# Two to eight further columns on the first linear matmul, and three steps moved between engines, in a graph attention kernel

## The chip, the cores and the metric

One Trainium2 chip, one of its cores. The metric is device time in microseconds, from the first to the last instruction of one execution with what the device spends around them. The kernel before takes 975.26 us, the median of three runs (974.92 to 975.65).

## The reference

32 batches, each with 256 rows of 384 features and a 256 x 256 matrix of zeros and ones, go through two layers of masked attention, then a residual and a layer norm:

```python
adj_tri = jnp.triu(adj, k=1)
diag_mask = jnp.triu(adj, k=0) - adj_tri
for l in range(L):
    m_left = jnp.einsum('bsh,oh->bso', h, W_left[l])
    m_right = jnp.einsum('bsh,oh->bso', h, W_right[l])
    u_left = jnp.einsum('bih,bjh->bij', h, m_left) / temper
    u_right = jnp.einsum('bih,bjh->bij', h, m_right) / temper
    u = u_left * adj_tri + u_left * diag_mask + u_right * jnp.swapaxes(adj_tri, 1, 2)
    delta_exp_u = jnp.exp(u) * adj
    attention = delta_exp_u / (jnp.sum(delta_exp_u, axis=2, keepdims=True) + 1e-10)
    h_lin = jnp.einsum('bsh,oh->bso', h, W_lin[l]) + b_lin[l]
    ctx = jnp.matmul(attention, h_lin)
    h = jax.nn.relu(_layer_norm(ctx, ln_a[l], ln_b[l]))
return _layernorm(x + h)
```

## The kernel before

The work is cut into 64 slots: eight quads of four batches (streams), each batch once per layer. A slot is a quad and a phase from 0 to 7; `layer` is phase // 4, `stream` is phase % 4, and `half` is phase % 2, the half of the double buffers that a slot uses, so an even slot has half 0. All is unrolled, every engine runs its own list in order, and semaphores order them.

Each fp32 operand of a matmul is split into an upper half "hi" in fp32r and a lower half "lo" that is the rest, and a product takes three passes: hi x hi, lo x hi, hi x lo. So most values are first cast ("hi", on ScalarE mostly) and then subtracted ("lo", on VectorE or GpSimd, called POOL).

TensorE's slot (`slot` at L514) has these stages: `project` blocks 0 and 1 (36 matmuls of 256 columns, L451, into the banks `both`), the `context` of the slot before (12, L504), `project` block 2 (18, L451, into `proj`), `linear` (18, L463) and two times `scores`, each with 9 matmuls for the last third of the linear (L478) and 9 for the scores (L484). `project` makes g = h W, `linear` and L478 make h W_lin, and the context multiplies the weights p by it. The loaded operand of `project` is the weight and h streams; in `linear` and `scores` h is loaded and the weight or g streams.

`FURTHER` is a number of columns by layer, (0, 2). In `project` the first matmul of block 0 streams that many columns more than the 256 that are needed. They land in columns that later matmuls write anew.

Around that, one slot's chain is: `mask_scores` on VectorE (masked, L807 and L811), `exponent` on ScalarE (expd, L619), then `weigh` on VectorE: for each of two blocks the product with adj (L820), the cast to pt_hi (L825) and the rest pt_lo (L827). The context waits for pt_lo and for hl_lo, which POOL makes (L1024). g of each block goes from its bank through `take_g` on ScalarE (wt_g_hi, L609) to `split_g` on VectorE (wt_g_lo, L792); block i of the linear waits for g_lo of block i, the scores for all three. h of the next slot is turned by VectorE (`transpose_h`, L763), cast by `take_h` on ScalarE (ht_hi, L591; in the second layer six passes, L593 and L595) and split by `split_h` on VectorE (ht_lo, L775). `copy_mask` (L602, L604) on ScalarE makes part of the mask in layer 0. The outputs of a slot of layer 1 are finished two slots later: `measure`, `out_variance` (out_var, L882) and `out_scalars` (out_shift, L896) on VectorE, out_inv on POOL (L1019) between them, and POOL's adds of c_row (L1043) and of the residual.

`project` of the next slot waits until masked of a block has been read from its bank (L807) and until ht_hi and ht_lo are there.

Of the kernel before, what the change touches and what calls it, by code (L numbers as in the profile page):

```python
# [66 lines left out]
def build(nc, x, adj, w_left, w_right, w_lin, b_lin, ln_a, ln_b, out):  # L67
# [11 lines left out]
    TILE = 32  # L79
    QUARTERS = P // TILE  # L80
    LINE = 64
    FURTHER = (0, 2)
    ROW = L * H + 2 * S
    DDOF = (H / (H - 1.0)) ** 0.5

    with ExitStack() as ctx:
# [321 lines left out]
        def _(pe):  # L408
# [13 lines left out]
            def project(s, c):  # L422
# [7 lines left out]
                for w, side in ((wr, 0), (wl, 1)):  # L430
                    if c == 0 and s.first_quad and s.phase == STREAMS:
                        pe.wait_ge(w_hi_ready, (2 + side + 1) * NH)
                        pe.wait_ge(w_lo_ready, (2 + side + 1) * NH)
                    if is_first(s):
                        pe.wait_ge(w_hi_ready, 2 * c + side + 1)
                    at = side * S


                    steps = [(k, a, b) for k in range(NH) for a, b in PASSES]
                    if is_first(s) and c == 0:  # L440
                        steps = [(k, a, b) for a, b in PASSES for k in range(NH)]
                    for step, (k, a, b) in enumerate(steps):
                        if is_first(s) and c == 0 and side == 0 and a == "hi":
                            pe.wait_ge(ht_hi_ready if b == "hi" else ht_lo_ready, k + 1)
                        if is_first(s) and a == "lo":
                            pe.wait_ge(w_lo_ready, 2 * c + side + 1)
                        if step == 0 and side == 0 and not is_first(s):
                            wide = S + FURTHER[s.layer] if c == 0 else S
                        else:
                            wide = S  # L450
                        last = nc.tensor.matmul(proj[c][:, at:at + wide], w[a][:, s.layer, k, c, :],  # L451
                                                turned(ht[b], s)[:, k * S:k * S + wide],
                                                start=(step == 0), stop=(step == len(steps) - 1))
                last.then_inc(g_done, 1)

            def linear(s, i):

                pe.wait_ge(g_lo_ready, s.done(NH, i + 1))
                if i == 0 and s.first_quad and s.stream == 0:
                    pe.wait_ge(wt_lo_ready, NH * (s.layer + 1))  # L460
                for k in range(NH):
                    for a, b in PASSES:
                        nc.tensor.matmul(proj[i][:, 0:S], ht[a][:, s.half, k, i * P:(i + 1) * P],  # L463
                                         wt[b][:, s.layer, k, 0:S],
                                         start=(k == 0 and a == b), stop=(k == NH - 1 and b == "lo"))

            def third_columns(s, part, k, j):
# [97 lines left out]
        def _(act):  # L565
# [50 lines left out]
            def exponent(s, j):  # L616
# [2 lines left out]
                nc.scalar.activation(expd[:, j, :], masked[:, j, j * P:j * P + S], ACT.Exp,  # L619
                                     scale=1.0 / TEMPER).then_inc(exp_ready, 1)  # L620

            def normalise(s):
                act.wait_ge(shift_ready, s.done_layer(1, 1))
                act.wait_ge(stored[s.stream], s.done_own(16, 0))
# [43 lines left out]
            def last_slot(s):  # L668
                prev, before = s.shift(-1), s.shift(-2)
                exponent(prev, 1)  # L670
                take_g(s, 0)
                rectify(before)
                take_g(s, 1)
# [8 lines left out]
            def slot(s):  # L682
# [2 lines left out]
                prev, before, nxt = s.shift(-1), s.shift(-2), s.shift(1)  # L685
                if exists(prev):
                    exponent(prev, 1)
                take_g(s, 0)
                if outputs(before):
                    rectify(before)  # L690
# [3 lines left out]
                if exists(nxt):  # L694
                    if s.first_quad and nxt.phase == STREAMS:
                        act.wait_ge(rows_loaded, 5 * 16)
                    take_h(nxt)
                if s.layer == 0 and not is_first(s):
                    copy_mask(s)
                if s.first_quad and 1 <= s.phase <= 2:  # L700
                    take_w(1, s.phase - 1)
                take_g(s, 2)
                if is_first(s):
                    copy_mask(s)
                if s.first_quad and 1 <= s.phase <= NH:
                    take_lin(1, (s.phase - 1,))
# [24 lines left out]

            def last():
                exponent(LAST, 1)
                for i in range(NS):
                    sum_block(LAST.shift(-1), i)
                finish(LAST.shift(-2))
# [10 lines left out]
        def _(dve):  # L747
# [64 lines left out]

            def weigh(s):
                for j in range(NS):
                    weigh_block(s, j)
                    split_p_block(s, j)

            def weigh_block(s, j):
                dve.wait_ge(exp_ready, s.done(NS, j + 1))
                nc.vector.tensor_tensor(expd[:, j], expd[:, j], adj_t[:, s.stream, j], ALU.mult).then_inc(weighed_ready, 1)  # L820

            def split_p_block(s, j):
                dve.wait_ge(weighed_ready, s.done(NS, j + 1))
                dve.wait_ge(ctx_done, s.done(NS, 0))
                nc.vector.tensor_copy(pt["hi"][:, j], expd[:, j]).then_inc(p_hi_ready, 1)  # L825
                dve.wait_ge(p_hi_ready, s.done(NS, j + 1))
                nc.vector.tensor_tensor(pt["lo"][:, j], expd[:, j], pt["hi"][:, j].bitcast(F32),  # L827
                                        ALU.subtract).then_inc(p_lo_ready, 1)

            def split_hl_late(s, i):  # L830
                dve.wait_ge(hl_hi_ready, s.done(NS, i + 1))
# [99 lines left out]
            def slot(s):  # L931
# [21 lines left out]
                if s.first_quad and 1 <= s.phase <= 2:  # L953
                    split_w(1, s.phase - 1)
                split_g(s, 2)
                if is_first(s):
                    transpose_adj(s)
                if outputs(before):
# [8 lines left out]
                add_bias(s, 0)  # L967
                if outputs(before):
                    out_scalars(before)
                split_h(nxt)  # L970
                mask_scores(s, 0)
                add_bias(s, 1)

# [143 lines left out]
```

## Time and profile before

| | before |
|---|---|
| median of three runs | 975.26 us (974.92 to 975.65) |
| the profiled execution | 975.41 us |
| its span, first to last instruction | 973.7 us |
| TensorE busy | 955.6 us, 98% |
| VectorE busy | 821.3 us, 84% |
| ScalarE busy | 522.7 us, 54% |
| GpSimd (POOL) busy | 387.0 us, 40% |

A busy TensorE is one that has a matmul in flight: matmuls overlap, so the share doesn't say how closely they follow each other. That is read from the time between starts, or from how long a counted stage takes in the chain of work. The chain is followed back from the last instruction to what released each step; where TensorE waits for nothing the chain runs along it, stage by stage, and where it waits the chain leaves for the engine that released it.

### The profile page before, as it was taken

To read this page: it belongs to the slowest core of one execution; us is meant where nothing else is said; L and a number is where in the kernel's file an instruction comes from. 1 tells how busy PE (TensorE), PEld (TensorE's weight loads), DVE (VectorE), ACT (ScalarE), POOL (GpSimd) and SP (SyncE) were. 2 spreads that over 40 slices of the span, in tenths; PEclk is the share of its full clock that TensorE was granted. 3 is DMA by queue.
4 is the path that set the end of the run, shared out by engine and by line. 5 is a ranking of instruction groups with operands and counts; after the bars stand their busy time and mean duration, and the time that the engine had idled before them with its cause. 6 is when DMAs were issued, how large, how long until landed. Compare 5 with 4: busy or idle time off the path is not lost.

```text
span 973.7 us, 21203 instructions
## 1 busy us (share of the span) xinstructions
PE 955.6 (98%) x7729; PEld 948.6 (97%) x7729; DVE 821.3 (84%) x1877; ACT 522.7 (54%) x1089; POOL 387.0 (40%) x423
## 2 busy tenths in 40 slices
PE   9999999999999999999999999999999999999994
PEld 8999999999999999999999999999999999999994
DVE  5887998879987899878998789978899788987796
ACT  4545654555545555456554565545655555554564
POOL 2222464225632355323563245522555225642242
PEclk9999999999999999999999999999999999999997
DMA  8743344233451334522444324532246232453101
GB/s 176 193 109 71 73 102 121 50 71 71 104 132 45 65 88 93 130 55 50 105 100 107 67 39 104 142 68 64 58 94 146 71 64 59 104 135 67 33 18 48
DMA packets 305463, 85.00 MB, mean 87 GB/s; under 512 B 268240, under 2 KB 305360, under 8 KB 305360
## 3 DMA queue, kind: packets, MB, share of 16 engines
q1 hardware_dynamic: 304016, 82.87, 37.8%
q8 instruction: 61, 1.00, 0.4%
q10 hardware_dynamic: 1344, 0.79, 0.3%
q14 instruction: 42, 0.34, 0.1%
HBM read 58.46 MB, written 25.17 MB: 86 GB/s over the span
## 4 chain that ended last, share of the span: by engine, by line
PE 86%; DVE 6%; issue 2%; ACT 2%; SPq 1%; DMA 1%; POOL 0%; POOLq 0%; DVEq 0%
PE both L451 23%; PE both L478 14%; PE both L484 14%; PE ctx_ps L504 12%; PE both L463 12%; PE proj L451 11%; DVE wt_g_lo L792 1%; DVE expd L820 1%; DVE h_t L763 1%; ACT h_t L595 1%; ACT ht_hi L593 1%; SPq L309 1%; DVE pt_hi L825 1%; DVE masked L807 1%; DVE adj_t L768 1%
## 5 line engine op out<-in xcount | busy, mean ns | idle before, releaser
L1024 POOL TENSOR_TENSOR hl_lo<-hl_full,hl_hi 128x384 fp32r<-128x384 f32 x127 | 150.5, 1185 | 215.1 <-ACT hl_hi L614 215.1
L614 ACT CAST hl_hi<-hl_full 128x384 fp32r<-128x384 f32 x128 | 65.8, 514 | 121.5 <-DVE hl_full L798 118.4
L609 ACT CAST wt_g_hi<-both 128x512 fp32r<-128x512 f32 x128 | 75.2, 588 | 86.5 <-PE both L451 84.0
L798 DVE TENSOR_TENSOR hl_full<-both,b_row 128x384 f32<-128x384 f32 x128 | 70.5, 550 | 55.6 <-PE both L478 54.6
L619 ACT ACTIVATE expd<-masked 128x256 f32<-128x256 f32 x128 | 53.6, 419 | 115.8 <-DVE masked L811 115.8
L478 PE MATMUL both<-wt_g_hi,ht_hi 128*128 128x256 f32 x384 | 109.5, 285 | 2.9 <-DVE wt_g_lo L792 2.1
L463 PE MATMUL both<-wt_g_hi,ht_hi 128*128 128x256 f32 x384 | 108.1, 282 | 0.0
L463 PE MATMUL both<-wt_g_hi,ht_lo 128*128 128x256 f32 x384 | 107.9, 281 | 0.0
L463 PE MATMUL both<-wt_g_lo,ht_hi 128*128 128x256 f32 x384 | 107.7, 281 | 0.0
L484 PE MATMUL both<-wt_g_lo,ht_hi 128*128 128x256 f32 x384 | 107.7, 280 | 0.0
L478 PE MATMUL both<-wt_g_lo,ht_hi 128*128 128x256 f32 x384 | 107.6, 280 | 0.0
L484 PE MATMUL both<-wt_g_hi,ht_hi 128*128 128x256 f32 x384 | 107.6, 280 | 0.0
L484 PE MATMUL both<-wt_g_hi,ht_lo 128*128 128x256 f32 x384 | 107.6, 280 | 0.0
L478 PE MATMUL both<-wt_g_hi,ht_lo 128*128 128x256 f32 x384 | 107.6, 280 | 0.0
L451 PE MATMUL both<-ht_hi,wr_hi 128*128 128x256 f32 (+1 forms) x384 | 107.5, 281 | 0.0
L1015 POOL TENSOR_TENSOR std<-moments,half 128x2 f32<-128x2 f32 x64 | 44.6, 696 | 157.6 <-DVE moments L843 157.6
L451 PE MATMUL both<-ht_hi,wr_lo 128*128 128x256 f32 x384 | 106.7, 279 | 0.0
L451 PE MATMUL both<-ht_lo,wr_hi 128*128 128x256 f32 x384 | 106.7, 279 | 0.0
L451 PE MATMUL both<-ht_lo,wl_hi 128*128 128x256 f32 x384 | 106.6, 278 | 0.0
L451 PE MATMUL both<-ht_hi,wl_hi 128*128 128x256 f32 x384 | 106.5, 278 | 0.0
L451 PE MATMUL both<-ht_hi,wl_lo 128*128 128x256 f32 x384 | 106.5, 278 | 0.0
L1050 POOL TENSOR_TENSOR zy<-zy,x_res 128x384 f32<-128x384 f32 x60 | 59.9, 1020 | 69.8 <-DVE pt_lo L827 69.8
(130 smaller groups left out, 3361.7 us busy)
## 6 DMA issues: line engine op xcount, KB each, us to landing
x_res<-in_x SPq DMA_DIRECT2D x32, 384.0 KB, 3.9
z_rows<-zy SPq DMA_DIRECT2D x32, 384.0 KB, 2.4
tiles<-z_rows SPq DMA_DIRECT2D x128, 96.0 KB, 3.1
tiles<-in_x SPq DMA_DIRECT2D x124, 96.0 KB, 3.2
out<-zy SPq DMA_DIRECT2D x31, 384.0 KB, 2.7
adj_tiles<-in_adj SPq DMA_DIRECT2D x128, 64.0 KB, 2.6
adj_stage<-in_adj SPq DMA_DIRECT2D x32, 256.0 KB, 3.1
w_stage<-in_L_gnn_W_lin SPq DMA_DIRECT2D x2, 576.0 KB, 6.3
```

The lines of the kernel that those rows point to most:

```text
L451: last = nc.tensor.matmul(proj[c][:, at:at + wide], w[a][:, s.layer, k, c, :], turned(ht[b], s)[:, k * S:k * S + wide], start=(step == 0), ...
L463: nc.tensor.matmul(proj[i][:, 0:S], ht[a][:, s.half, k, i * P:(i + 1) * P], wt[b][:, s.layer, k, 0:S], start=(k == 0 and a == b), stop=(k ...
L478: last = nc.tensor.matmul(proj[j][:, S:2 * S].rearrange("p (n r) -> p n r", n=2), ht[a][:, s.half, k, j * P:(j + 1) * P], third_columns(s, ...
L484: last = nc.tensor.matmul(score[j], ht[a][:, s.half, k, j * P:(j + 1) * P], g[b][:, k, (j + 1) * P:(j + 3) * P], start=(k == 0 and a == b) ...
L504: last = nc.tensor.matmul(ctx_ps[:, i, 0:wide], pt[a][:, j, i * P:(i + 1) * P], hl[b][:, j, 0:wide], start=(j == 0 and a == b), stop=(j == ...
L609: nc.scalar.copy(g["hi"][:, c, :], proj[c][:, :]).then_inc(g_hi_ready, 1)
L614: nc.scalar.copy(hl["hi"][:, i, 0:H], hl_full[:, i, :]).then_inc(hl_hi_ready, 1)
L619: nc.scalar.activation(expd[:, j, :], masked[:, j, j * P:j * P + S], ACT.Exp, scale=1.0 / TEMPER).then_inc(exp_ready, 1)
L798: nc.vector.tensor_tensor(hl_full[:, i, :], proj[i][:, 0:H], b_row[:, s.layer, :], ALU.add).then_inc(hl_full_ready, 1)
L1015: nc.gpsimd.tensor_tensor(std[:, :], moments[:, :, 1], half[:, :], ALU.pow).then_inc(std_ready, 1)
L1024: nc.gpsimd.tensor_tensor(hl["lo"][:, i, 0:H], hl_full[:, i, :], hl["hi"][:, i, 0:H].bitcast(F32), ALU.subtract).then_inc(hl_lo_ready, 1)
L1050: nc.gpsimd.tensor_tensor(yi, yi, x_res[:, s.stream, i, :], ALU.add).then_inc(resid_ready, 1)
```

## The change

There are four edits. `FURTHER` becomes a table by layer and half: block 0 of `project` has two further columns in even slots of both layers and none in odd slots. `FURTHER_LIN` is new: the first matmul of `linear` block 0 streams 2 or 4 further columns in layer 0 (even, odd slots) and 8 or 6 in layer 1. The cast to pt_hi moves from VectorE to ScalarE (`take_p`, between `exponent` of block 1 and `take_g` of block 0); on VectorE the two products now come first, then the two subtractions. `split_h` moves on VectorE from behind `out_scalars` to right behind `split_g` of block 2, and `copy_mask` on ScalarE from ahead of `take_g` of block 2 to behind it.

```diff
-    FURTHER = (0, 2)
+    FURTHER = ((2, 0), (2, 0))
+    FURTHER_LIN = ((2, 4), (8, 6))
...
-                            wide = S + FURTHER[s.layer] if c == 0 else S
+                            wide = S + FURTHER[s.layer][s.half] if c == 0 else S
...
-                        nc.tensor.matmul(proj[i][:, 0:S], ht[a][:, s.half, k, i * P:(i + 1) * P],
-                                         wt[b][:, s.layer, k, 0:S],
+                        wide = S + FURTHER_LIN[s.layer][s.half] if i == 0 and k == 0 and a == b else S
+                        nc.tensor.matmul(proj[i][:, 0:wide], ht[a][:, s.half, k, i * P:(i + 1) * P],
+                                         wt[b][:, s.layer, k, 0:wide],
...
+            def take_p(s):
+                act.wait_ge(ctx_done, s.done(NS, 0))
+                for j in range(NS):
+                    act.wait_ge(weighed_ready, s.done(NS, j + 1))
+                    nc.scalar.copy(pt["hi"][:, j], expd[:, j]).then_inc(p_hi_ready, 1)
...
                     exponent(prev, 1)
+                    take_p(prev)
                 take_g(s, 0)
...
-                if s.layer == 0 and not is_first(s):
-                    copy_mask(s)
...
                 take_g(s, 2)
-                if is_first(s):
+                if s.layer == 0:
                     copy_mask(s)
...
             def weigh(s):
                 for j in range(NS):
-                    weigh_block(s, j)
-                    split_p_block(s, j)
...
+                    dve.wait_ge(exp_ready, s.done(NS, j + 1))
+                    nc.vector.tensor_tensor(expd[:, j], expd[:, j], adj_t[:, s.stream, j],
+                                            ALU.mult).then_inc(weighed_ready, 1)
+                for j in range(NS):
+                    dve.wait_ge(p_hi_ready, s.done(NS, j + 1))
+                    nc.vector.tensor_tensor(pt["lo"][:, j], expd[:, j], pt["hi"][:, j].bitcast(F32),
+                                            ALU.subtract).then_inc(p_lo_ready, 1)
...
                 split_g(s, 2)
+                split_h(nxt)
                 if is_first(s):
                     transpose_adj(s)
...
                     out_scalars(before)
-                split_h(nxt)
                 mask_scores(s, 0)
```

The instructions of each engine, as they stand in the built program, show it at three places. The first is TensorE in an even slot of layer 1, where block 2 of the projection ends and the linear begins, and where the next slot's block 0 begins (an odd slot); before:

```order
L451 MATMUL proj<-ht_hi,wl_lo 128x256
L451 MATMUL proj<-ht_lo,wl_hi 128x256
L463 MATMUL both<-wt_g_hi,ht_hi 128x256
L463 MATMUL both<-wt_g_hi,ht_lo 128x256
...
L484 MATMUL both<-wt_g_lo,ht_hi 128x256
L451 MATMUL both<-ht_hi,wr_hi 128x258
L451 MATMUL both<-ht_hi,wr_lo 128x256
```

and in the change:

```order
L452 MATMUL proj<-ht_hi,wl_lo 128x256
L452 MATMUL proj<-ht_lo,wl_hi 128x256
L466 MATMUL both<-wt_g_hi,ht_hi 128x264
L466 MATMUL both<-wt_g_hi,ht_lo 128x256
...
L487 MATMUL both<-wt_g_lo,ht_hi 128x256
L452 MATMUL both<-ht_hi,wr_hi 128x256
L452 MATMUL both<-ht_hi,wr_lo 128x256
```

The linear's first matmul has become 264 columns wide, the next block 0's first one has lost its two. No matmul has moved.

The second is VectorE in slot 0 of a quad, from the products with adj on; before, in two pieces (the same three for the second block, the turned h and the context's statistics lie between them):

```order
L820 TENSOR_TENSOR expd<-expd,adj_t 128x256
L825 CAST pt_hi<-expd 128x256
L827 TENSOR_TENSOR pt_lo<-expd,pt_hi 128x256
...
L792 TENSOR_TENSOR wt_g_lo<-proj,wt_g_hi 128x512
L870 BN_STATS out_stats<-zy 128x6 x2
L879 BN_AGGR out_moments<-out_stats 128x2 x2
L882 TENSOR_SCALAR out_var<-out_moments 128x2
L798 TENSOR_TENSOR hl_full<-both,b_row 128x384
L896 SCALAR_TENSOR_TENSOR out_shift<-out_moments,out_inv 128x2
L775 TENSOR_TENSOR ht_lo<-h_t,ht_hi 128x768
L807 TENSOR_TENSOR masked<-both,mask 128x384
```

and in the change:

```order
L826 TENSOR_TENSOR expd<-expd,adj_t 128x256 x2
L830 TENSOR_TENSOR pt_lo<-expd,pt_hi 128x256 x2
...
L802 TENSOR_TENSOR wt_g_lo<-proj,wt_g_hi 128x512
L785 TENSOR_TENSOR ht_lo<-h_t,ht_hi 128x768
L873 BN_STATS out_stats<-zy 128x6 x2
L882 BN_AGGR out_moments<-out_stats 128x2 x2
L885 TENSOR_SCALAR out_var<-out_moments 128x2
L808 TENSOR_TENSOR hl_full<-both,b_row 128x384
L899 SCALAR_TENSOR_TENSOR out_shift<-out_moments,out_inv 128x2
L817 TENSOR_TENSOR masked<-both,mask 128x384
```

The two casts are gone from VectorE, and ht_lo stands ahead of the outputs' statistics.

The third is ScalarE in the same slot; before:

```order
L619 ACTIVATE expd<-masked 128x256
L609 CAST wt_g_hi<-both 128x512
L640 ACTIVATE zy<-zy 128x384 x2
L609 CAST wt_g_hi<-both 128x512
L591 CAST ht_hi<-h_t 128x256 x3
L602 COPY mask<-adj_stage 128x128
L604 COPY mask<-adj_t 128x128
L609 CAST wt_g_hi<-proj 128x512
L634 ACTIVATE zy<-zy,inv_std 128x384 x2
```

and in the change:

```order
L622 ACTIVATE expd<-masked 128x256
L629 CAST pt_hi<-expd 128x256 x2
L612 CAST wt_g_hi<-both 128x512
L649 ACTIVATE zy<-zy 128x384 x2
L612 CAST wt_g_hi<-both 128x512
L594 CAST ht_hi<-h_t 128x256 x3
L612 CAST wt_g_hi<-proj 128x512
L605 COPY mask<-adj_stage 128x128
L607 COPY mask<-adj_t 128x128
L643 ACTIVATE zy<-zy,inv_std 128x384 x2
```

The casts to pt_hi stand between the exponent and g of block 0, the two copies behind g of block 2.

## Rows read from the trace of the kernel before

Each group names its view. Chain rows give the start in us, the length in us, the engine, tile and line, and how many instructions run together.

**Rows 1.** The page: busy time by engine, and granted TensorE clock in 40 slices.
```profile
PE 955.6 (98%) x7729; PEld 948.6 (97%) x7729; DVE 821.3 (84%) x1877; ACT 522.7 (54%) x1089; POOL 387.0 (40%) x423
PEclk9999999999999999999999999999999999999997
```

**Rows 2.** Waits of TensorE: who for what, us in total, times, longest.
```profile
PE both L478 <- DVE wt_g_lo L792: 2.1, 3, 1.0
```

**Rows 3.** Chain in time (start us, us, what): layer 0 of the fourth quad.
```profile
363.53 4.24 PE both L451 x36
...
378.30 4.47 PE both L451 x36
382.77 2.20 PE ctx_ps L504 x12
...
387.10 2.06 PE both L463 x18
389.15 1.24 PE both L478 x9
390.39 1.02 PE both L484 x9
...
393.46 4.24 PE both L451 x36
...
417.13 0.28 ACT mask L602
...
417.52 0.59 ACT wt_g_hi L609
...
418.88 1.33 PE both L478 x9
```

**Rows 4.** The same chain: layer 1 of that quad, and the next quad's start.
```profile
423.39 4.10 PE both L451 x36
427.48 2.11 PE ctx_ps L504 x12
...
431.65 2.12 PE both L463 x18
433.77 1.06 PE both L478 x9
...
481.89 4.24 PE both L451 x36
```

**Rows 5.** Groups by line and form (busy us, mean ns): the wider matmul.
```profile
L451 PE MATMUL both<-ht_hi,wr_hi 128*128 128x258 f32 x32 | 9.0, 281 | 0.0
```

**Rows 6.** Timeline (start us, us, what) of TensorE, first quad, slots 0 and 1.
```profile
20.54 0.28 PE L484 MATMUL both<-wt_g_hi,ht_hi 128*128 128x256 f32 x1
...
21.56 0.28 PE L451 MATMUL both<-ht_hi,wr_hi 128*128 128x256 f32 x1
...
25.80 0.34 PE L504 MATMUL ctx_ps<-hl_hi,pt_hi 128*128 128x386 f32 x1
```

**Rows 7.** Chain in time: blocks 0 and 1 of slot 1, sixth quad.
```profile
615.03 4.34 PE both L451 x36
```

**Rows 8.** Timelines of POOL and VectorE: end of slot 0, fifth quad.
```profile
492.23 1.98 POOL L1043 TENSOR_TENSOR zy<-zy,c_row 128x384 f32<-128x384 f32 x2 [1.40 <-ACT zy L634]
...
493.33 0.90 DVE L882 TENSOR_SCALAR out_var<-out_moments 128x2 f32<-128x2 f32 x1
...
495.13 0.96 DVE L775 TENSOR_TENSOR ht_lo<-h_t,ht_hi 128x768 fp32r<-128x768 f32 x1
496.00 0.55 DVE L807 TENSOR_TENSOR masked<-both,mask 128x384 f32<-128x384 f32 x1
```

**Rows 9.** Timelines of VectorE and ScalarE in the last slot of quad four.
```profile
470.62 0.29 DVE L825 CAST pt_hi<-expd 128x256 fp32r<-128x256 f32 x1
470.95 0.42 DVE L827 TENSOR_TENSOR pt_lo<-expd,pt_hi 128x256 fp32r<-128x256 f32 x1
...
472.89 1.02 ACT L591 CAST ht_hi<-h_t 128x256 fp32r<-128x256 f32 x3 [0.91 <-DVE h_t L763]
```

More of the change, by code:

```diff
@@ L687, in slot @@
                     exponent(prev, 1)
+                    take_p(prev)
                 take_g(s, 0)
@@ L733, in last @@
                 exponent(LAST, 1)
+                take_p(LAST)
                 for i in range(NS):
@@ L814, in weigh @@
                 for j in range(NS):
-                    weigh_block(s, j)
-                    split_p_block(s, j)
[L818 to L828, printed above, removed]
+                    dve.wait_ge(exp_ready, s.done(NS, j + 1))
[5 more added lines that the diff above has]
+                                            ALU.subtract).then_inc(p_lo_ready, 1)
             def split_hl_late(s, i):
```

## The prediction

> **What bounds the kernel now.** I read the totals first. TensorE is busy 98% of the span, VectorE 84%, ScalarE 54%, and the granted TensorE clock is at its full level in every slice but the last [rows 1]. Next the list of TensorE's waits: inside the stream of slots it names one kind, 2.1 us in three places [rows 2]. So TensorE is the bound and seems to stand still almost nowhere. The third view is the chain of work in order of time, which cuts TensorE's stream into stages, and there the reader is to see something that busy shares hide: **the same number of matmuls of the same shape takes two different times.** Blocks 0 and 1 of the projection (L451 on "both", 36 matmuls) take 4.24 us in some slots and 4.10 in others [rows 3, 4]. The nine matmuls of a scores group (L478 or L484) take 1.06 us mostly and 1.02 in slot 1; the linear's 18 (L463) take 2.12 mostly and 2.06 in slot 1 [rows 3, 4]. Per matmul that is 113 to 114 ns (1.02/9, 4.10/36) or 118 ns (1.06/9, 4.24/36), and nothing between. I call them the fast and the slow pace. A pace is entered with the first matmuls of a stage and then held: slot 1 enters the linear fast and has 1.02 in its scores [rows 3]; every slot of layer 1 enters it slow and has 1.06 [rows 4].
>
> What goes with a fast entry? In layer 1 block 0 starts with one matmul of 258 columns instead of 256 (32 of that form, [rows 5]), and its 36 take 4.10; in layer 0, without it, 4.24 [rows 3, 4]. With 256 columns the block is slow behind slow scores (363.53 and 481.89, behind layer 1) and behind fast ones too: 393.46, an even slot, follows 1.02s, and in the first quad slot 1, an odd one, takes from 21.56 to 25.80 = 4.24 us, with the nine matmuls ahead of it fast (20.54 to 21.56) [rows 3, 4, 6]. Two columns more go with 0.14 us less per pair of blocks.
>
> **The change, part by part.** Slots are numbered 0 to 7 in a quad; 0 to 3 are layer 0. A quad takes 481.89 - 363.53 = 118.36 us: slot 0 14.77, slot 1 15.16, slots 2 and 3 29.93, the four layer-1 slots 58.50, 14.625 each [rows 3, 4].
>
> *Columns in the linear* (2, 4, 8, 6 by kind of slot). No row has such a matmul. One bound: nothing happens, 2.12 + 4 x 1.06 = 6.36 us. The other: the pace turns fast as for block 0, 2.06 + 4 x 1.02 = 6.14, worth 0.22 in nearly every slot. The row it is nearest to is the 258-column entry of block 0, so I take fast, for all four kinds; each kind that stays slow costs 16 x 0.22 = 3.5 us.
>
> *Columns in block 0.* Even layer-0 slots gain them: 4.24 becomes 4.10. Odd layer-1 slots lose them, between 4.10 and 4.24. By the width, the rows of layer 0 say 4.24; by the layer, with the same weights and the same moving tile, layer-1 blocks take 4.10 [rows 4]; and one odd slot behind a short wait took 4.34, wait and all, with 256 columns, where its like at 378.30 took 4.47 [rows 3, 7], so width alone does not decide. I leave each kind with its own rows: odd layer-1 slots 4.10, odd layer-0 slots 4.24. Each choice is worth 16 x 0.14 = 2.2 us over the kernel.
>
> On the page "TensorE: Matmul & The Clock Gate" (section "Back-to-back issue gap") the Trainium skill has the warm gap grow with the columns, N/2.4 + 2.5 ns. By that rule added columns can only cost: an estimate of 0.8 ns for two, under 0.2 us in the whole kernel. The trace disagrees with it in these stages: the block that 258 columns open is the shorter one [rows 4, 5].
>
> *Waits in layer 0.* Slot 1 has three: 4.47 - 4.24 = 0.23 at its start, 2.20 - 2.11 = 0.09 at the context, 1.24 - 1.02 = 0.22 before its scores, 0.54 in all [rows 3, 4]. Slots 2 and 3 take 29.93 - 2 x 14.77 = 0.39 more than two of slot 0, and it stands in slot 3 ahead of the scores (1.33 for 1.06) [rows 3].
> The start of slot 1 waits for masked (L807), which VectorE reaches at 496.00. Ahead of it stand out_var, 0.90 us for two elements a partition and not over before POOL's adds of c_row end at 494.21, and ht_lo, 0.96 [rows 8]. ht_lo moves up behind g_lo of block 2, into time that POOL takes from VectorE anyway, and two casts (pt_hi, 0.33 us from start to start, [rows 9]) leave VectorE. masked comes some 0.8 us sooner: the 0.23 goes, also for a TensorE that is 0.36 earlier there.
> Slot 3's wait is a path that the chain shows: masked, expd, pt, adj_t, g_lo, h_t, six ScalarE passes, two mask copies, g_hi, g_lo. The copies, 417.13 to 417.52, go behind g_hi (0.39) [rows 3], and the casts give 0.3 to 0.45. That covers the 0.39. Slot 1's other two waits hang on pt_lo and on statistics behind it; the casts' 0.3 to 0.45 and the earlier masked cover them.
> What is late next: g_lo of block 2, by these sums 0.3 to 0.5 us ahead of the scores.
>
> *p's casts on ScalarE.* 128 casts of the form that takes 1.02/3 = 0.34 us there [rows 9], ahead of take_g of block 0, which TensorE needs no sooner than the linear, 8.3 us into a slot. VectorE now does product, cast, rest, twice, until 470.95 + 0.42 = 471.37 [rows 9]. After, it does two products and two rests, with ScalarE's casts beside the second product; by the same lengths pt_lo of block 1 ends near 470.8, and TensorE did not wait for 471.37. It costs nothing while it comes no later than now; 0.14 sooner is wanted where block 0 turns fast.
>
> *First quad.* Its layer-1 slots gain like the others (4 x 0.22 = 0.9). Slots 0 to 3 are held by weights and loads; 0.3 us in three of them, an estimate from the casts and the copies, makes 0.9. *Tail.* Ahead of the last context the rest of block 0 (pt_lo) comes behind the second product, so an estimate of 0.2 us later, and the end with it.
>
> **The sum.** A fast slot is 14.625 - 0.06 - 4 x 0.04 = 14.41; with a slow block 0 it is 14.55. Six and two make 115.56, 2.80 less per quad; 0.93 of it are waits. Seven quads 19.6, the first 1.8, the tail 0.2 back: 21.2. The profiled execution took 975.41 (the median of the timed runs is 975.26): 975.4 - 21.2 = **954.2 us**.
>
> **Rivals.**
> *Block 0 in odd slots otherwise.* All fast: 952.0. All slow: 956.4. Layer 0's rows speak for the second, [rows 7] for the first. I count both with the forecast, 0.60 together, 952 to 957.
> *One to three kinds of linear stay slow*, since an entry seems to hang on little and each kind has its own number: 957.7, 961.2 or 964.7 (with slow odd slots 2 more). 0.20.
> *The columns do nothing*: linear and scores as now (14 us less gain), even layer-0 blocks slow too (2.2), waits gone: about 968 to 970. For it speaks that no row shows a wider linear. The skill's rule above would give the same. Against it: [rows 4, 5]. 0.08.
> *ScalarE's queue becomes the bound*, ending slower: exponent, then both casts, wait in order behind VectorE's products, and pt_lo of block 1 lands so late that the context waits, in all 64 slots. It decides from 21.2/64 = 0.33 us of waiting a slot, some 0.9 us later than I work out; at 0.6 us of waiting it is 954.2 + 38 = 992. Against it: ScalarE is busy 54%, and each step has a length in the rows. 0.06. New waits that just eat the gain, within 0.2% of now (973.5 to 977.4, about what a measurement of this kernel can tell from no change): 0.03. Under 950: 0.03.
>
> **How the numbers follow.** Faster: 0.60 + 0.20 + 0.08 + 0.03 = 0.91. The range takes the forecast with its neighbours and the half-successes: 950 to 966, 0.80; columns without effect, new waits and anything below 950 are left out.
>
> **What would show it.** In the chain after: L463 x18 at 2.06 and L478 and L484 at 1.02 in every slot show the linear's columns right; 2.12 and 1.06 in a kind show that kind wrong. Blocks 0 and 1 at 4.10 in slots 0, 2, 4, 6 and 4.24 in 1 and 3; slots 5 and 7 tell which bound held. No 1.24, 1.33 or 4.47 left in layer 0. pt_lo of block 1 some 0.5 us earlier in its slot. The prediction is wrong if the context's 2.11 grows, or if stages opened by wider matmuls stay slow.

## The result, and the profile after

| | before | after |
|---|---|---|
| median of four runs each, same chip | 975.09 us (974.24 to 975.65) | 961.6 us (961.11 to 961.92) |
| ratio | | 0.9866, 95% interval 0.9853 to 0.9879 |
| the profiled execution, its span | 975.41 us, 973.7 us | 961.11 us, 959.4 us |

The kernel is 13.5 us faster; 21.2 were forecast. The page's busy times and granted clock answer to [rows 1]:

```profile
PE 942.5 (98%) x7729; PEld 940.0 (98%) x7729; DVE 808.6 (84%) x1749; ACT 563.7 (59%) x1217; POOL 386.7 (40%) x423
...
PEclk9999999999999999999999999999999999999997
```

The clock is as before and TensorE is still at 98%. ScalarE has gained the 128 casts and 41.0 us. VectorE has lost the 128 casts, 37.6 us at 0.294 us each, but only 12.7 us of busy time; that is the first sign that something there got longer.

The chain in order of time, third quad (start us, length us, what), answers to [rows 3, 4]:

```profile
242.51 4.09 PE both L452 x36
...
250.77 2.06 PE both L466 x18
252.83 1.02 PE both L481 x9
...
256.91 4.19 PE both L452 x36
261.10 2.11 PE ctx_ps L507 x12
...
267.33 1.05 PE both L481 x9
...
285.85 4.24 PE both L452 x36
...
300.41 4.09 PE both L452 x36
...
308.67 2.12 PE both L466 x18
310.79 1.06 PE both L481 x9
...
315.03 4.24 PE both L452 x36
...
323.44 2.06 PE both L466 x18
...
358.75 0.35 PE both L452 x3
```

The reader is to see three things. In this quad the waits of layer 0 are gone: no 4.47, 2.20, 1.24 or 1.33; what is left of them is 0.10 in slot 1's first 4.19 and 0.03 in its 1.05. The linear (L466) and the nine matmuls behind it (L481) are fast, 2.06 and 1.02, in every slot of layer 0 and in the odd slots of layer 1. And the even slots of layer 1, those with 8 further columns, are as slow as ever: 2.12 and 1.06. Block 0 with no further columns takes 4.24 in slots 3, 5 and 7. The quad takes 358.75 - 242.51 = 116.24 us; it took 118.36 (fourth quad, [rows 3, 4]) and was forecast at 115.56.

### The profile page after: what moved, and what is told of

It reads as the page before. It is cut to its first block, busy times and chain, and to the rows that moved or that the text cites. A ratio compares the mean times of both kernels' runs of the same rounds, so it can differ in the third digit from the quotient of the medians.

```text
span 959.4 us, 21139 instructions
## 1 busy us (share of the span) xinstructions
PE 942.5 (98%) x7729; PEld 940.0 (98%) x7729; DVE 808.6 (84%) x1749; ACT 563.7 (59%) x1217; POOL 386.7 (40%) x423
## 4 chain that ended last, share of the span: by engine, by line
PE 91%; DVE 5%; issue 1%; POOL 1%; DMA 1%; ACT 1%; SPq 0%; POOLq 0%; DVEq 0%; ACTq 0%
PE both L452 26%; PE both L481 13%; PE both L487 13%; PE ctx_ps L507 13%; PE proj L452 13%; PE both L466 13%; DMA w_stage<-in_L_gnn_W_lin 1%; DVE wt_g_lo L802 1%; DVE expd L826 0%; DVE masked L817 0%; DVE stats L841 0%; DVE h_t L773 0%; DVE masked L821 0%; PE ctx_ps L514 0%; DVE adj_t L778 0%
## 5 line engine op out<-in xcount | busy, mean ns | idle before, releaser
L1027 POOL TENSOR_TENSOR hl_lo<-hl_full,hl_hi 128x384 fp32r<-128x384 f32 x127 | 129.6, 1020 | 207.7 <-ACT hl_hi L617 207.7
L481 PE MATMUL both<-wt_g_hi,ht_hi 128*128 128x256 f32 x384 | 107.2, 279 | 1.4 <-DVE wt_g_lo L802 1.0
L466 PE MATMUL both<-wt_g_hi,ht_hi 128*128 128x256 f32 (+4 forms) x384 | 107.4, 280 | 0.0
L466 PE MATMUL both<-wt_g_lo,ht_hi 128*128 128x256 f32 x384 | 106.7, 278 | 0.0
L466 PE MATMUL both<-wt_g_hi,ht_lo 128*128 128x256 f32 x384 | 106.7, 278 | 0.0
L481 PE MATMUL both<-wt_g_hi,ht_lo 128*128 128x256 f32 x384 | 106.6, 278 | 0.0
L481 PE MATMUL both<-wt_g_lo,ht_hi 128*128 128x256 f32 x384 | 106.6, 278 | 0.0
L487 PE MATMUL both<-wt_g_hi,ht_hi 128*128 128x256 f32 x384 | 106.6, 277 | 0.0
L487 PE MATMUL both<-wt_g_hi,ht_lo 128*128 128x256 f32 x384 | 106.6, 277 | 0.0
L1046 POOL TENSOR_TENSOR zy<-zy,c_row 128x384 f32<-128x384 f32 x62 | 82.5, 1350 | 45.7 <-ACT zy L643 45.7
L817 DVE TENSOR_TENSOR masked<-both,mask 128x384 f32<-128x384 f32 x128 | 70.9, 554 | 26.7 <-PE both L487 24.9
```

Source lines behind the costliest of these rows:

```text
L466: nc.tensor.matmul(proj[i][:, 0:wide], ht[a][:, s.half, k, i * P:(i + 1) * P], wt[b][:, s.layer, k, 0:wide], start=(k == 0 and a == b), st ...
L481: last = nc.tensor.matmul(proj[j][:, S:2 * S].rearrange("p (n r) -> p n r", n=2), ht[a][:, s.half, k, j * P:(j + 1) * P], third_columns(s, ...
L487: last = nc.tensor.matmul(score[j], ht[a][:, s.half, k, j * P:(j + 1) * P], g[b][:, k, (j + 1) * P:(j + 3) * P], start=(k == 0 and a == b) ...
L817: nc.vector.tensor_tensor(masked[:, j, :], score_row[j], mask[:, s.stream, j, :], ALU.mult).then_inc(masked_ready, 1)
L1027: nc.gpsimd.tensor_tensor(hl["lo"][:, i, 0:H], hl_full[:, i, :], hl["hi"][:, i, 0:H].bitcast(F32), ALU.subtract).then_inc(hl_lo_ready, 1)
L1046: nc.gpsimd.tensor_tensor(yi, yi, c_row[:, :], ALU.add).then_inc(affine_ready, 1)
```

## The experiments

Each ratio is to the kernel before on the same chip, with its 95% interval.

**The moves alone.** The three moved steps stay, the columns are as before the change.

```diff
-    FURTHER = ((2, 0), (2, 0))
-    FURTHER_LIN = ((2, 4), (8, 6))
+    FURTHER = ((0, 0), (2, 2))
+    FURTHER_LIN = ((0, 0), (0, 0))
```

> The three moves between engines alone: block 0 has its columns by layer as before (0, 2), the linear none. If the moves only remove the waits of layer 0 (0.93 us in the quad of rows 3 and 4, of which slots 0 to 3 keep 14.77 each at the slow pace): a quad of 4 x 14.77 + 58.50 = 117.58 us, 0.78 less than before, seven times, and 1.2 in the first quad as in the change's own profile: about 968.5 us. If the moves gave nothing and all came from the columns: 975. If they gave everything: 961.6.

969.06 us (968.13 to 970.64), ratio 0.9936 (0.9918 to 0.9953). From the second quad on all slots of layer 0 take 14.77 us, those of layer 1 14.63, but slot 7 of most quads 14.66, and slots 30 and 31 14.80 and 14.85. So at the slow pace the moves take away the waits of layer 0 and bring small new ones in layer 1.

**The columns alone.** Both tables of the change, with the steps on VectorE and ScalarE where they stood before; against the kernel before:

```diff
-    FURTHER = (0, 2)
+    FURTHER = ((2, 0), (2, 0))
+    FURTHER_LIN = ((2, 4), (8, 6))
...
```

> The columns of both tables alone, every engine in the order of before. If pace and waits add: 961.6 + (975.1 - 968.5) = 968 us, with L463 at 2.06 in slots 0 to 3, 5 and 7 of a quad and at 2.12 in slots 4 and 6. If VectorE's lateness in layer 0 is what sets those slots, a faster TensorE only waits longer there: the quad keeps about 59.86 us in layer 0 and gains 0.1 in layer 1, 974 us. 961.6 would mean that the moves are worth nothing.

975.18 us (974.27 to 976.53), ratio 1.0001 (0.9991 to 1.001): nothing. Its chain, layer 0 of the fourth quad, and its list of TensorE's waits (us in total, times, longest):

```profile
363.41 4.09 PE both L452 x36
367.50 2.20 PE ctx_ps L506 x12
...
371.82 2.06 PE both L465 x18
373.89 1.23 PE both L480 x9
375.11 1.02 PE both L486 x9
...
378.17 0.16 issue
378.34 4.48 PE both L452 x36
```

```profile
PE both L480 <- DVE wt_g_lo L794: 4.1, 10, 1.1
```

The stages do turn fast (4.09, 2.06, 1.02), and each is followed by a wait that eats it: 0.09 in the context, 0.21 ahead of the scores, 0.16 and 0.24 at the next block 0. The four slots of layer 0 together take 59.98 us there (15.09, 15.01, 14.61, 15.27), and took 15.16 + 29.93 + 14.77 = 59.86 before [rows 3]. Whose path that is, the run with the casts back on VectorE shows below. The four of layer 1 take 58.35, 0.15 less than before, as they do in the change (58.34): there no wait eats the columns, but two of the four slots have 8 of them and two have lost those of block 0. The terms of my sum are not additive: the moves alone give 0.64%, the columns alone nothing, both together 1.34%.

**Widths of the linear, one per quad.** All kinds of slot get the same number, so that width and kind come apart.

```diff
-    FURTHER_LIN = ((2, 4), (8, 6))
+    LIN_BY_QUAD = (0, 0, 2, 4, 6, 8, 12, 16)
...
-                        wide = S + FURTHER_LIN[s.layer][s.half] if i == 0 and k == 0 and a == b else S
+                        wide = S + LIN_BY_QUAD[s.quad] if i == 0 and k == 0 and a == b else S
```

> The change, but the linear's first matmul has a width by quad, for all four kinds of slot: none further in quads 0 and 1, then 2, 4, 6, 8, 12, 16. Theory: the pace of the entry hangs on the width, and the 8 of the even layer-1 slots is a wrong number for them: then L466 takes 2.06 and its scores 1.02 there at some other width, 2, 4 or 6 most likely, and 2.12 and 1.06 at none and at 8. Rival: those slots cannot enter fast, whatever the width: 2.12 in slots 4 and 6 of every quad. Rival: any width works in the other kinds, so 2.06 in all of slots 0 to 3, 5, 7 from quad 2 on. The time is no verdict here; near 962 to 968.

963.38 us in one run. Its chain in the quads with 2 and with 8 columns:

```profile
251.58 2.06 PE both L466 x18
...
600.21 2.12 PE both L466 x18
```

From the second quad on 0, 8 and 16 are slow in all four kinds of slot; 2, 4, 6 and 12 are fast in all four but for one slot right behind a wait. The kind of slot doesn't matter, the number does. On the page "TensorE: Matmul & The Clock Gate", section "Back-to-back issue gap", the Trainium skill gives N/2.4 + 2.5 ns for the isolated gap of one warm matmul, which grows with the columns, and says that in a stream the load and the matmul together set the spacing. By the formula, which the prediction took for these stages, columns can only cost. The trace disagrees: the 18 matmuls that 258 columns open take 2.06 us, those that 264 open 2.12 and those that 256 open 2.12.

**More widths, and a second entry at block 1 of the linear.** By quad, columns at (block 0, block 1):

```diff
-    FURTHER_LIN = ((2, 4), (8, 6))
+    LIN_BY_QUAD = ((10, 0), (8, 2), (2, 8), (0, 2), (10, 0), (14, 0), (24, 0), (32, 0))
...
-                        wide = S + FURTHER_LIN[s.layer][s.half] if i == 0 and k == 0 and a == b else S
+                        wide = S + LIN_BY_QUAD[s.quad][i] if k == 0 and a == b else S
```

> The change, but the first matmuls of the linear's blocks 0 and 1 have widths by quad: (8, 2) in quad 1, (2, 8), (0, 2), (10, 0), (14, 0), (24, 0), (32, 0) in quad 7. Theory from the sweep, where 0, 8 and 16 stayed slow and 2, 4, 6 and 12 turned fast: a number of columns that 8 divides changes nothing, every other one turns the pace. So quads 4 and 5 (10, 14) have the linear at 2.06 and scores at 1.02, quads 6 and 7 (24, 32) 2.12 and 1.06; quads 1 and 3 turn fast at block 1, with scores at 1.02; quad 2 is fast and stays so. Rival: small amounts turn the pace and large ones do not (12 being near the edge): 14 is slow as well. Rival: the pace is set at the stage's first matmul alone, and block 1 changes nothing: quads 1 and 3 slow. Rival: any widening upsets a fast pace: quad 2 slow from block 1 on. The time is no verdict.

963.25 us in one run. The chain in the quads with 14 and with 24 columns:

```profile
644.09 2.13 PE both L466 x18
646.21 1.06 PE both L481 x9
...
717.54 2.08 PE both L466 x18
719.62 1.02 PE both L481 x9
```

10 and 24 are fast, 14 and 32 slow, in every slot that has no wait. So the theory falls: 8 divides 24, which turns the pace, and does not divide 14, which does not. The rival of small and large amounts falls too, as 14 is slow and 24 fast. (8, 2) and (0, 2) turn fast at block 1 (L481 at 1.02 behind a slow first half of L466). (2, 8) turns slow there, so 8 columns more can also end a fast pace; the rival said so. The chain of that quad shows something else:

```profile
256.09 4.09 PE both L452 x36
...
266.45 1.06 PE both L481 x9
...
270.69 4.24 PE both L452 x36
```

256.09 is an odd slot's block 0 with 256 columns, fast behind slow scores; 270.69 an even one with 258, slow behind slow scores. Between block 0 and its width stands something that the pace of the scores alone doesn't tell.

**The one number.** 8 becomes 6 in the even slots of layer 1, and nothing else.

```diff
-    FURTHER_LIN = ((2, 4), (8, 6))
+    FURTHER_LIN = ((2, 4), (6, 6))
```

> The change with 6 instead of 8 further columns in the linear of even layer-1 slots, nothing else. Theory: that one number cost 16 x 0.22 = 3.5 us: 961.4 - 3.5 = 957.9 us. Rival: a faster even slot makes the odd one behind it wait: 960 to 961.4.

958.26 us (957.52 to 958.81), ratio 0.9828 (0.9812 to 0.9845). Those slots go from 14.62 to 14.40 or 14.44 (slot 30, with a wait in it, stays at 14.79), and the median falls by 3.3 us, where 3.5 were expected. In the profiled executions slots 8 to 62 take 2.0 us less (798.2 for 800.2), since the rival came too, in small: a faster slot 6 makes slot 7 wait, which takes 14.60 to 14.62 in all quads but one and took 14.55.

**Widths of block 0, one per quad.**

```diff
-    FURTHER = ((2, 0), (2, 0))
+    BY_QUAD = (0, 0, 2, 4, 6, 8, 12, 16)
...
-                            wide = S + FURTHER[s.layer][s.half] if c == 0 else S
+                            wide = S + BY_QUAD[s.quad] if c == 0 else S
```

> The change, but block 0's first matmul has a width by quad, for all kinds of slot: none further in quads 0 and 1, then 2, 4, 6, 8, 12, 16. Theory: two columns more make the odd slots fast too, so their 36 matmuls take 4.10 instead of 4.24 from quad 2 on, and in quad 1 all slots take 4.24. Rival: odd slots behind fast scores stay slow with two and need another width. Rival: the width counts as an amount of time, so that some of the larger ones are slow again, as 8 is in the linear of even layer-1 slots. Near 959 to 963.

960.32 us in one run. With 0, block 0 is slow in every slot; with 2 it is fast in every undisturbed slot, odd ones too (14.41 us a slot). The widths do not sort as in the linear: behind fast scores 4, 6, 8 and 12 are fast and 16 slow; behind slow ones 2, 6, 8, 12 and 16 are fast and 4 slow. This stays open.

**Two columns everywhere.** The two misses mended at once.

```diff
-    FURTHER = ((2, 0), (2, 0))
-    FURTHER_LIN = ((2, 4), (8, 6))
+    FURTHER = ((2, 2), (2, 2))
+    FURTHER_LIN = ((2, 2), (2, 2))
```

> The change with two further columns in every slot, for block 0 and for the linear. Theory: the 8 of the even layer-1 slots (16 x 0.22 = 3.5 us) and the 0 of the odd slots (31 x 0.14 = 4.3) are what the forecast missed; if VectorE and POOL keep up, 961.4 - 7.8 = 953.6 us, with 14.41 us in nearly every slot. Rival: the engines beside TensorE have no more to give, and a faster TensorE waits for masked or for g_lo of block 2: 957 to 961.

956.93 us (956.59 to 957.68), ratio 0.9818 (0.9804 to 0.9833). Most slots take 14.41, but slot 7 now starts with a wait in nearly all quads (14.61 to 14.68), slot 1 enters slow in five of the seven steady ones (14.64), and slots 30, 32 and 41 take 14.79, 14.79 and 15.05: the rival's new waits.

**The casts back on VectorE**, all else as in the change.

```diff
-                take_p(prev)
...
+                nc.vector.tensor_copy(pt["hi"][:, j], expd[:, j]).then_inc(p_hi_ready, 1)
```

> The change with the casts to pt_hi back on VectorE and in the old order there; columns, ht_lo's place and the mask copies as in the change. Theory: the casts' 0.66 us a slot on VectorE are most of what lets TensorE take the columns' gain, so the waits of layer 0 come back, with up to 0.66 us in slots 0 and 1: 966 to 972 us. Rival: ht_lo's place and the copies do the work, and the casts only moved between engines that have time: 961 to 963.

976.07 us (974.87 to 978.44), ratio 1.0013 (1.0004 to 1.0023): the whole gain is gone, which is more than my theory had. Its chain leaves TensorE at 335.34 us in quad three, runs along VectorE for 49 us, with steps on ScalarE and POOL, and reaches TensorE again only here, in quad four:

```profile
383.84 0.30 DVE pt_hi L832
384.17 0.44 DVE pt_lo L834
...
384.65 1.85 PE ctx_ps L507 x9
...
390.69 1.25 PE both L481 x9
...
405.48 1.30 PE both L481 x9
```

The context waits for pt_lo, the scores (1.25, 1.30) for g_lo. So without the move of the casts nothing of the gain is left, the columns' share included, and the next two runs show that each of the other two moves can go back with hardly a loss. Two things stay unparted. The move of the casts brings the new order on VectorE with it (both products first). And the casts were not moved alone, with ht_lo and the copies at their old places; on the 49 us of this chain one ht_lo takes 1.79 us (at 344.82) for 0.96.

**h's lower half back behind out_shift**, all else as in the change.

```diff
-                split_h(nxt)
...
                     out_scalars(before)
+                split_h(nxt)
```

> The change with ht_lo back behind out_shift on VectorE, everything else as in the change. Theory: its place is what brings masked in time for the start of slot 1, and now that slots are shorter it is wanted by 0.23 + 0.36 us there, so that wait comes back in seven quads, and a little in slot 7: 964 to 966 us. Rival: in its new place ht_lo meets POOL's adds of c_row (1.78 us for 0.96 in slot 6 of the run with two columns everywhere), so the place gives back what it takes: 961 to 962.

960.02 us (958.7 to 961.31), ratio 0.9841 (0.9828 to 0.9855): no loss: my theory of the new place fell. The wait at the start of slot 1 comes back by some 0.05 us, not by 0.59: slots 0 and 1 together take 28.95 to 29.21 in the steady quads, and 28.94 to 29.33 in the change. That the median is 1.6 us below the change's says little of the place: between the two profiled executions lie 1.3 us, and of these slots 8 to 62 have 0.4 (799.8 for 800.2), the first quad takes some 0.4 away, and the end of the kernel has 1.3. There the chain shows the last five matmuls, in the change and then in this run:

```profile
946.65 1.62 PE ctx_ps L514 x5
```

```profile
946.07 0.90 PE ctx_ps L514 x5
```

Ahead of the last context TensorE waits 3.1 us in both. In the change its granted clock is 0.50, the level of 1.2 GHz, from 945.40 on; in this run it stays at 1.00, the level of 2.4 GHz.

Why the new place is worth so little, two views show. The groups by line (busy us, mean ns of one) of the change on VectorE and POOL:

```profile
L785 DVE TENSOR_TENSOR ht_lo<-h_t,ht_hi 128x768 fp32r<-128x768 f32 x63 | 74.0, 1174 | 0.0
...
L1046 POOL TENSOR_TENSOR zy<-zy,c_row 128x384 f32<-128x384 f32 x62 | 82.5, 1350 | 45.7 <-ACT zy L643 45.7
```

ht_lo took 0.96 and two adds of c_row 1.98 us before [rows 8]; now 63 ht_lo take 1174 ns on average, and an add 1350. The timelines of VectorE and POOL at the end of slot 30 of the change, POOL last:

```profile
455.38 1.78 DVE L785 TENSOR_TENSOR ht_lo<-h_t,ht_hi 128x768 fp32r<-128x768 f32 x1
...
458.41 0.17 DVE L885 TENSOR_SCALAR out_var<-out_moments 128x2 f32<-128x2 f32 x1
...
459.83 0.56 DVE L817 TENSOR_TENSOR masked<-both,mask 128x384 f32<-128x384 f32 x1 [0.27 <-issue]
```

```profile
455.33 2.71 POOL L1046 TENSOR_TENSOR zy<-zy,c_row 128x384 f32<-128x384 f32 x2 [1.54 <-ACT zy L643]
```

In its new place ht_lo starts 0.05 us behind POOL's first add and lengthens by 0.8, and POOL's pair by 0.7: they work almost one after another (0.99 + 0.96 + 0.99 = 2.94 us, against 2.71 from POOL's start to its end). The Trainium skill has this as a lock: on the page "SBUF — State Buffer", section "SBUF: two separate sides", a VectorE operation with two SBUF inputs and a GpSimd operation that reads SBUF exclude each other, and the second one blocks. The trace agrees to those 0.23 us. In the old place ht_lo lies behind the adds, and only the small out_var meets them (0.90 [rows 8], 0.63 at this spot with ht_lo late). The same spot in the kernel with ht_lo at its old place, the timelines of VectorE and POOL:

```profile
458.90 0.96 DVE L785 TENSOR_TENSOR ht_lo<-h_t,ht_hi 128x768 fp32r<-128x768 f32 x1
459.78 0.55 DVE L817 TENSOR_TENSOR masked<-both,mask 128x384 f32<-128x384 f32 x1
```

```profile
459.15 1.57 POOL L1027 TENSOR_TENSOR hl_lo<-hl_full,hl_hi 128x384 fp32r<-128x384 f32 x1 [0.40 <-ACT hl_hi L617]
```

There ht_lo keeps its length and POOL's hl_lo behind it gets longer (1.57 us, 1.02 in the change): the old place too has a meeting, but there POOL pays for it. VectorE is busy 790.9 us there, 17.7 less than in the change; POOL 385.3, against 386.7. Slots 30 to 32 take 14.62, 14.55 and 14.46; in the change 14.79, 14.51 and 14.79. The longer ht_lo alone doesn't make that wait: in slot 22 of the change it takes the same 1.78 us, masked follows out_shift at once (343.20), and TensorE waits for nothing. In slot 30 the 0.27 us of idle time ahead of masked come on top. So in the change the lengthening uses up time to spare; what it costs where there is none, the last run below shows.

**The mask copies back ahead of g_hi 2**, all else as in the change.

```diff
+                if s.layer == 0 and not is_first(s):
+                    copy_mask(s)
...
                 take_g(s, 2)
-                if s.layer == 0:
+                if is_first(s):
                     copy_mask(s)
```

> The change with the mask copies back ahead of g_hi of block 2, everything else as in the change. Theory: they matter in slot 3 alone, where six ScalarE passes stand ahead of g_hi; with the casts off VectorE that path has 0.3 us to spare, the copies take 0.39 and the linear is 0.06 shorter: a wait of 0.1 to 0.2 in seven slots, and a slow or fast pace by chance behind it: 962 to 964 us. Rival: the spare is larger and nothing waits: 961.4. Rival: other slots wait too: over 965.

960.88 us (960.28 to 962.84), ratio 0.9854 (0.984 to 0.9867): no loss in the time. In the trace there is a small one: slot 3 stays at 14.55 to 14.59 in five of the seven steady quads; in two its scores slip to the slow pace (14.72 and 14.73), and block 0 of the slot behind is slow too (14.78 for 14.62). Slots 8 to 62 take 801.1 us, 0.9 more than in the change. The time hides it, as the last context ran at the full granted clock in this run.

**Two columns everywhere, and the rectify ahead of the casts on ScalarE.**

```diff
-    FURTHER = ((2, 0), (2, 0))
-    FURTHER_LIN = ((2, 4), (8, 6))
+    FURTHER = ((2, 2), (2, 2))
+    FURTHER_LIN = ((2, 2), (2, 2))
...
+                if outputs(before):
+                    rectify(before)
+                if exists(prev):
                     take_p(prev)
                 take_g(s, 0)
-                if outputs(before):
-                    rectify(before)
```

> Two columns everywhere, and on ScalarE the outputs' last rectifying pass ahead of the casts to pt_hi instead of behind g_hi of block 0. Theory: ScalarE idles 0.79 us there for VectorE's product; POOL's residual adds then start some 0.6 us sooner, and the path through POOL to g_lo of block 2 in slot 1 gets clear: 0.1 to 0.4 us in slot 1 of each quad, 955 to 956.5 us. Rival: the pass is 0.94 us and makes pt_hi 0.15 us later, so the context waits in the three slots of a quad that have it: 957 to 959.

958.35 us (957.13 to 958.88), ratio 0.9821 (0.9808 to 0.9835): no better than two columns alone. The theory fell; slot 6 gets a new wait of 0.26 us ahead of slot 7's block 0.

**Two columns everywhere, and h's lower half at its old place**: the casts, the copies and the widths that the runs above speak for.

```diff
-    FURTHER = ((2, 0), (2, 0))
-    FURTHER_LIN = ((2, 4), (8, 6))
+    FURTHER = ((2, 2), (2, 2))
+    FURTHER_LIN = ((2, 2), (2, 2))
...
-                split_h(nxt)
...
                     out_scalars(before)
+                split_h(nxt)
```

> Two columns everywhere, and ht_lo back behind out_shift on VectorE. Theory: with two columns everywhere, slots 6 and 7 of each quad wait 0.2 to 0.3 us because ht_lo (1.78 us for 0.96) and POOL's adds of c_row stand in each other's way; back in its old place ht_lo lets masked come some 0.3 us sooner there, and slot 0 waits some 0.06 more for it: 956.9 - 1.7 + 0.4 = 955.5 us, and no wait at the start of slot 7. Rival: the place is worth nothing either way with shorter slots, or ht_lo is late for slot 1 by the 0.36 us that slots lost: 957 to 959.

954.16 us (953.59 to 955.54), ratio 0.9779 (0.9766 to 0.9793): the best of all. The group of ht_lo, and the chain at the start of slot 1 in quad four:

```profile
L785 DVE TENSOR_TENSOR ht_lo<-h_t,ht_hi 128x768 fp32r<-128x768 f32 x63 | 60.2, 955 | 0.0
```

```profile
370.31 4.38 PE both L452 x36
```

Slots 8 to 62 take 794.2 us, against 796.6 with ht_lo ahead, so here the place shows in the slots themselves. ht_lo is back at 955 ns, no slot 7 waits, and slots 2 to 7 of a steady quad take 14.41 each. What is left is slot 1 (14.49 to 14.74): its block 0 has a short wait in it and is mostly slow behind it (4.38 in the chain, 4.24 without the wait).

## Why the prediction was right, and where it was wrong

The forecast time was missed; the range held since it took in kinds of slot that stay slow. Against the profiled execution the forecast is 961.1 - 954.2 = 6.9 us short. The even layer-1 linear is 16 x 0.21 = 3.4 of it, the odd layer-1 block 0 is 16 x 0.14 = 2.2, and waits that the forecast did not have are 1.0 (slots 30, 32, 41 and 42, at 14.79, 14.79, 14.90 and 14.51, where their like have 14.62, 14.41, 14.53 and 14.41). 0.3 is left; in this profile the first slot starts 0.50 us later than before (6.84 for 6.34), which no term of the sum holds.

- *Two paces, entered with a stage's first matmuls and held.* Right: in every kernel the stages took 2.06 or 2.12, 1.02 or 1.06, 4.09 or 4.24, beside waits, and held the pace unless a wait or a second wider matmul came in between. That columns can turn the linear fast, for which no row of before stood, is shown by the sweep; that they do nothing is refuted.
- *"So I take fast, for all four kinds."* Wrong for one: 8 columns leave the linear slow, in any kind of slot. By the prediction's own sign, "stages opened by wider matmuls stay slow", its mechanism failed there: a wider matmul does not as such make a fast entry. That 2, 4 and 6 do was luck, as no row of before told them from 8, and 14 would have failed as well. The rival of one slow kind is what came; its 957.7 and the slow odd slots' 2 make 959.7, and the new waits' 1.0 make 960.7. The single number, mended, gave 3.3 us back by the medians.
- *"By the layer", odd layer-1 block 0 at 4.10.* Wrong: 4.24. In the change the rows of layer 0, which went by the width, were the better guide; the row that spoke for the layer [rows 7] was a poor one. I had read one 4.34 with a wait in it as evidence against the plain ones. That the width alone doesn't decide is so all the same: 256 columns ran at 4.09 in the run with a second entry (256.09 there).
- *Waits of layer 0 go.* Right in size in five of the seven steady quads (0.93 a quad forecast, some 0.1 left); slots 32, 41 and 42 of the other two still wait, by 0.1 to 0.4. The reason given for slot 1's start was wrong: ht_lo did not move "into time that POOL takes from VectorE anyway", it moved into POOL's adds, and both got longer. With ht_lo at its old place slots 0 and 1 together are hardly longer than with it ahead (28.95 to 29.21, against 28.94 to 29.33). The copies, to which I gave the 0.39 of slot 3, can go back at a cost of 0.9 us in slots 8 to 62. So the size came out by luck: what was put down to three moves goes nearly all with the casts and their order.
- *The casts cost nothing on ScalarE.* Right. One takes 0.407 us, the pair 0.72 from start to end; from the first product to the last rest VectorE's path takes 2.53 us (345.74 to 348.27 in slot 23), where it took 3.16 (468.21 to 471.37). "pt_lo of block 1 some 0.5 us earlier in its slot" did not come, though: it ends 4.23 us behind the slot's first matmul and ended 4.27 behind it, since the first product now starts 1.70 us behind that matmul and started 1.11 behind it. ScalarE's queue did not become the bound: TensorE's list has no wait for pt_lo but the tail's.
- *The sum of separate terms.* It hid that in layer 0 the columns are worth nothing until VectorE's path is shorter. I forecast the columns' 0.22 and 0.14 a slot beside 0.93 of waits; the run with the columns alone shows 0 in all, a loss of 0.12 a quad in layer 0 and a gain of 0.15 in layer 1.
- *"No 1.24, 1.33 or 4.47 left in layer 0."* The list of TensorE's waits in the change, which answers to [rows 2], has one for g_lo where it had three:

```profile
PE both L481 <- DVE wt_g_lo L802: 1.0, 1, 1.0
```

It ends at 17.83 us, in the very first slot, where before one of 1.0 ended at 17.37; the other two of before, 0.6 and 0.5 in slots 1 and 2, are gone. None of the waits of the fourth quad was long enough for that list, before or after. Slot 41 has a new one like them, 0.37 us more than its like. The chain there leaves TensorE and goes over ScalarE and POOL:

```profile
610.34 0.43 ACT zy L649
...
611.91 1.01 POOL zy L1053
612.92 0.70 POOL mask L1038
613.62 0.70 POOL mask L1039
...
614.37 0.71 POOL std L1018
...
615.99 0.69 DVE wt_g_lo L802
```

With the casts ahead of it on ScalarE the rectify (L649) comes later, POOL's residual and two mask operations follow it, and std, then g_lo, wait behind them. But with two columns everywhere and the rectify ahead of the casts slot 41 still takes 14.88, and with ht_lo at its old place 14.75, where the other steady quads have 14.49 to 14.63. Only with the moves alone, at the slow pace, does it take 14.77 like its neighbours. What sets this one slot apart stays open.

## What to carry to other kernels

Divide a counted stage's time by its matmuls, stage by stage: a busy share of 98% hid two paces 4% apart, and a change of two columns moved a stage from one to the other, while a change of eight did not, nor one of 14, so such a number is to be swept, not reasoned out. A bound at its limit gains nothing from being made faster while the engine that feeds it has no room: shorten the feeder first, then measure both edits alone and together. Before an operation is moved into another engine's busy time, look whether the two lengthen each other there, and which of them has time to spare. Compare stretches of the trace beside the whole time: here the clock of the last context alone was worth more than a step that had been moved.

## What the runs showed of the hardware that was not expected

- At the same granted clock a matmul of 256 columns with a load of its own takes 113 to 114 or 118 ns from start to start, for whole stages. In the linear's entry 2, 4, 6, 10, 12 and 24 further columns give the first, 0, 8, 14, 16 and 32 the second. What sorts them is open; so is the entry of block 0, where 8 were fast and 4 and 16 went either way with what ran ahead.
- A short wait can turn an entry fast: slot 1 of the change has a wait of 0.10 us in its 4.19, and its 256 columns run at the pace of 4.09. In the last kernel 258 columns with a wait in their 4.38 ran slow. So a wait goes with a change of pace in either direction.
- POOL's adds and VectorE's two-operand subtraction lengthen each other to 2.71 and 1.78 us from 1.98 and 0.96.
- After 3.1 us of waiting ahead of the kernel's last context the granted clock of TensorE fell to 0.50 in the change and stayed at 1.00 with ht_lo at its old place; the last five matmuls took 1.62 and 0.90 us. Why one execution falls and the other doesn't is open.
- VectorE stood idle 0.27 us ahead of masked at 459.83, and TensorE behind it, with no releaser in the profile. With ht_lo at its old place the list of VectorE's waits has no such entry. In the runs with ht_lo ahead slot 30 takes 14.79 to 15.01 every time, but for the run with the casts back on VectorE (14.62). Its cause is open.
